# Idle matmuls ahead of the value scores of ten attention units

## Chip, cores and metric

The kernel runs on one Trainium2 chip (trn2) on 8 cores. Each core does the same program on its own stretch of the audio; nothing is exchanged between them. The metric is the device time in microseconds of the slowest core, lower is better.

## What is computed

A raw audio batch (8 rows of 120,000 samples) goes through seven strided convolutions, each with a layer norm over the channels and a GELU, then a last norm and a projection to 192 channels (`_L0_tok_ref`). On the tokens comes one attention layer and one feed-forward layer with experts, both with a residual. Cut to what the change touches, the attention is:

```python
qkv = xb @ w_qkv.T                                   # 12 heads of 16
scores0 = einsum('bhqd,bhkd->bhqk', q[:, :, :1], k) * scale
out0    = softmax(scores0) @ v                       # the first position: queries against keys
vn = v / max(norm(v), EPS)
scores_vv = einsum('bhqd,bhkd->bhqk', vn[:, :, 1:], vn) * scale
out_vv  = softmax(scores_vv) @ v                     # all others: values against values
out = concat([out0, out_vv]) @ w_proj.T + b_proj
```

Attention is over the 8 batch rows' worth of positions that share a group, so a group's scores are one 128 x 128 matrix per head.

## The kernel before

About four fifths of the time is the convolution tower. The part of interest is the one behind it, `tokens_part`, where a core has 3 groups (`GROUPS`) of 128 tokens (`TOK`), 12 heads, and 192 channels (`D`). Every engine has its own program there, written out by hand in the order in which it is to run; they meet in semaphores (`S[...]`), and `pe.wait_ge(S["x"], n)` holds everything behind it on that engine.

The value scores are computed in 12 units (`UNITS_VV`), each with three heads of one group. For unit n:

- TensorE (`vv_scores(n)`, line 1506) does three matmuls of 64 contraction rows by 128 columns, one per head, into one of four PSUM banks, `VV_BANKS[n % 4]`. Even units read rows 0 to 63 of the turned values, odd units rows 64 to 127. Units 0 to 3 wait for the turned values (`vt_v`, `vt_s`); from unit 4 on a unit waits until the one four before it has left its bank (`p_low`, n - 3).
- ScalarE takes the exponential twice, once into the f16 weights (`weights_turned_high`, line 1693, `p_high_a`) and once in place in the bank (line 1694, `ex`). For units 5 and 9 (`VV_VECTOR`) it does the second alone, and VectorE makes the f16 copy (line 1856).
- VectorE subtracts the two into `weights_turned_low` (`split_unit`, line 1858), which raises `p_low` and frees the bank.

Between the units TensorE does other work of fixed places: `query_scores` behind units 3 and 4 (`QS_AT`, lines 1472 and 1476), a projection `again` behind units 4, 6 and 7 (`AGAIN_AT`, lines 1425 to 1452), and `query_weights_turn` behind units 7, 8 and 9 (`QT_AT`, lines 1514 and 1515). The last of these waits for ScalarE's exponential of the query scores (line 1698, `ex0`), which waits for VectorE (line 1871). VectorE's `query_weights_low` (line 1863, `p0_low`) makes the low part of the turned query weights.

Behind the last unit TensorE mixes values by weights: `mix(g)` (lines 1523 to 1525) is 36 matmuls of 17 columns for each group, and it waits for the group's units (`p_low` 4, 8, 12) and for all of `p0_low`. VectorE divides by the sums (`mixed_over_sum`, lines 1878 and 1879), TensorE turns the result (`mixed_turn`, lines 1544 and 1545), ScalarE and VectorE split it into halves (lines 1708, 1709, 1894, 1895), TensorE multiplies by the output projection (`out_proj`, lines 1552 to 1557, 15 matmuls of 192 columns), and VectorE takes the norm's statistics (lines 1911 and 1913). Gate and experts follow.

The kernel already has idle matmuls elsewhere: `keep_warm(count)` (line 1389) issues `count` matmuls of 128 x 128 weights by 512 columns of f16 on convolution weights, into bank 7, and nobody reads them. None stands among the units or the mixes; one call of 6 (`FILL["experts norm"]`) stands behind `out_proj`.

Of the kernel before, what the change touches and what calls it, by code (L numbers as in the profile page):

```python
# [18 lines left out]
CH = 128  # L19
# [14 lines left out]
COLS = 512  # L34
# [1237 lines left out]
NORMED_BANKS = ((0, 1), (2, 3))  # L1272

VV_VECTOR = (5, 9)
FAR = float(2.0 ** 100)
EXPERTS, INTER = 8, 128
NFE = EXPERTS + 1
# [13 lines left out]
def tokens_part(nc, keep, wt, out, S, link, out_left):  # L1291
# [3 lines left out]
    with ctx:  # L1295
# [3 lines left out]
        B = [ctx.enter_context(nc.psum_tensor(f"bank{k}", [128, COLS], f32)) for k in range(8)]  # L1299
# [57 lines left out]
        def high_weights_count(n):  # L1357

            return sum((u in VV_VECTOR) == (n in VV_VECTOR) for u in range(n + 1))

        def unit_scores(n):
            return B[VV_BANKS[n % len(VV_BANKS)]][:, 0:NTOK].rearrange("p (c q) -> p c q", c=CHUNKS)[:, :, GPOS:]

        def unit_weights(part, n):
            g, half, third = UNITS_VV[n]
            return P[part][:, g, 6 * third + half:6 * third + 6:2, GPOS:]

        def g_cols(g):
            return slice(g * TOK, (g + 1) * TOK)
# [15 lines left out]
        def _(pe):  # L1385
# [12 lines left out]
            for g in range(GROUPS):  # L1398
                k = 0
                for tap in range(TAPS[6]):  # L1400
                    c = 257 + 2 * TOK * g + tap
                    for part, w in ((0, WH), (0, WL), (1, WH)):
                        last = nc.tensor.matmul(B[0][:, g_cols(g)], H5[:, part, c:c + 2 * TOK - 1:2], w[:, 14 + tap, :],
                                                start=(k == 0), stop=(k == 5))
# [55 lines left out]
            for g in range(GROUPS):  # L1460
                for c in range(CHUNKS):
                    n = g * CHUNKS + c
# [31 lines left out]
            def vv_scores(n):  # L1494

                g, half, third = UNITS_VV[n]
                bank = VV_BANKS[n % len(VV_BANKS)]
                rows = slice(VSLOT * half, VSLOT * (half + 1))
                if n < len(VV_BANKS):
                    pe.wait_ge(S["vt_v"], 4)  # L1500
                    pe.wait_ge(S["vt_s"], 2 if n >= 2 else 1)
                else:
                    pe.wait_ge(S["p_low"], n - len(VV_BANKS) + 1)
                for k in range(3):
                    c = 3 * third + k
                    last = nc.tensor.matmul(B[bank][:, k * TOK:(k + 1) * TOK], VT[0][rows, c, g_cols(g)], VT[1][rows, c, g_cols(g)],
                                            start=True, stop=True)
                last.then_inc(S["vv"], 1)
# [19 lines left out]
            for n in range(len(UNITS_VV)):  # L1528
                vv_scores(n)
                for k, chunks in enumerate(((0, 1), (2,))):  # L1530
                    if n == QS_AT[k]:
                        pe.wait_ge(S["qb"], CHUNK)
                        query_scores(QUERY_BANKS[k], chunks)
                if n in AGAIN_AT:
                    again(AGAIN_AT.index(n))
                if n in QT_AT:
                    query_weights_turn(QT_AT.index(n))
# [39 lines left out]
            for g in range(GROUPS):  # L1577
                c = g_cols(g)
# [52 lines left out]
        def _(act):  # L1631
# [58 lines left out]
            for n in range(len(UNITS_VV)):  # L1690
                act.wait_ge(S["vv"], n + 1)
                if n not in VV_VECTOR:
                    A(unit_weights(0, n), unit_scores(n), ACT.Exp, scale=0.25).then_inc(S["p_high_a"], 1)  # L1693
# [38 lines left out]
        def _(dve):  # L1732
# [120 lines left out]
            def split_unit(n):  # L1853
                dve.wait_ge(S["ex"], n + 1)
                if n in VV_VECTOR:
                    v.tensor_copy(unit_weights(0, n), unit_scores(n)).then_inc(S["p_high"], 1)
                dve.wait_ge(S["p_high" if n in VV_VECTOR else "p_high_a"], high_weights_count(n))
                v.tensor_tensor(unit_weights(1, n), unit_scores(n), unit_weights(0, n), ALU.subtract).then_inc(S["p_low"], 1)  # L1858
# [209 lines left out]
def layout(inputs):  # L2068
# [32 lines left out]
    for j in range(GPOS):  # L2101
        near_l[j, j::GPOS] = FAR
        near_r[j, j::GPOS] = 1.0
    near_l[GPOS], near_r[GPOS] = -FAR, 1.0

# [33 lines left out]
```

## Time and profile before

| | |
|---|---|
| median of 3 runs | 256.91 us (256.78 to 257.26) |
| span of the profiled execution, slowest core (core 2) | 256.0 us |
| spans of the cores | 253.2 to 256.0 us |
| TensorE busy, of the span | 91% |
| VectorE busy | 80% |
| ScalarE busy | 64% |
| GpSimd busy | 55% |

The span is counted from the first to the last instruction; no time of its own is kept for the profiled execution, and the runs' median lies 0.9 us over its span. TensorE's busy share counts a matmul until its result is out, and matmuls overlap, so a busy TensorE is not one at its peak. The profile cuts the span into 40 slices of 6.4 us; the row PEclk gives the clock that TensorE was granted in each, in tenths of full speed (9 is 90% or more).

### The profile page before, as it was taken

What the parts mean: (1) busy time and instruction counts of PE and PEld (TensorE: products, weight loads), DVE (VectorE), ACT (ScalarE), POOL (GpSimd) and SP (SyncE); (2) the same over time, 40 slices, a digit from 0 to 9 for tenths busy, and PEclk for the clock granted to TensorE, in tenths of its full rate; (3) what the DMA queues carried; (4) which work ended last, traced back from release to release, by engine and by line L of the source; (5) the groups of instructions that cost most, each with busy time, mean ns of one, the idle gap of its engine ahead of it and who ended that gap; (6) DMA issues with size and microseconds to landing.
All of it is one profiled execution on the core that took longest, in us unless ns stands there. A gap on an engine that the chain in (4) does not pass through costs nothing. (4 is left out here: it accounts for less than half of the span.)

```text
span 256.0 us, 7081 instructions; the slowest of 8 cores (253.2 to 256.0 us)
## 1 busy us (share of the span) xinstructions
PE 233.6 (91%) x2663; PEld 180.1 (70%) x2663; DVE 205.9 (80%) x701; ACT 163.7 (64%) x309; POOL 141.8 (55%) x166
## 2 busy tenths in 40 slices
PE   8698989999899999999998999799998997979994
PEld 3246858987898999899977997464444674746663
DVE  2658988999897998899875998977568968867975
ACT  2108697499478949877895763558165697645440
POOL 3414779569848958786886744393970050003341
PEclk9869999999999999999999999999999998589999
DMA  4601140013014003001700000000000000000001
GB/s 108 175 8 41 46 136 2 32 45 118 16 35 123 23 22 115 1 3 41 213 3 4 4 3 0 3 1 0 0 3 0 3 1 1 4 3 0 0 3 46
DMA packets 7554, 8.86 MB, mean 35 GB/s; under 512 B 1909, under 2 KB 6208, under 8 KB 7520
## 3 DMA queue, kind: packets, MB, share of 16 engines
q1 hardware_dynamic: 7326, 8.25, 11.1%
q8 instruction: 21, 0.34, 0.6%
q10 hardware_dynamic: 194, 0.16, 0.4%
q14 instruction: 13, 0.11, 0.1%
HBM read 6.76 MB, written 0.29 MB: 28 GB/s over the span
## 5 line engine op out<-in xcount | busy, mean ns | idle before, releaser
L443 POOL TENSOR_TENSOR act<-gelu,act 128x512 f16<-128x512 f32 (+2 forms) x91 | 94.8, 1050 | 44.0 <-ACT act L407 33.1
L615 PE MATMUL Y<-conv_w_high,act 128*128 128x128 f16 x1104 | 103.9, 219 | 4.5 <-POOL act L443 3.6
L615 PE MATMUL Y<-conv_w_low,act 128*128 128x128 f16 x552 | 95.9, 219 | 0.0
L615 PEld LDWEIGHTS Y<-conv_w_high,act 128*128 128x128 f16 x1104 | 87.4, 98 | 9.0 <-POOL act L443 5.7
L1091 ACT ACTIVATE gelu<-E,ident_and_gains,gain_scaled 128x512 f32<-128x512 f32 (+2 forms) x91 | 68.2, 756 | 39.6 <-PE E L659 20.3
L615 PEld LDWEIGHTS Y<-conv_w_low,act 128*128 128x128 f16 x552 | 54.1, 98 | 4.1 <-issue 0.7
L407 ACT ACTIVATE act<-gelu 128x512 f16<-128x512 f32 (+2 forms) x81 | 48.8, 610 | 0.8 <-POOL act L435 0.6
L877 DVE BATCH_NORM_STATS2 stats<-Y 128x6 f32<-128x256 f32 x96 | 36.4, 419 | 6.1 <-PE Y L615 5.7
L637 PE MATMUL E<-ident_and_gains,scaled 128*128 128x128 f32 x186 | 28.7, 276 | 2.8 <-DVE scaled L893 2.2
L893 DVE TENSOR_TENSOR scaled<-Y,rsqrt_g 128x512 f32<-128x512 f32 (+3 forms) x49 | 30.6, 658 | 0.8
L2010 POOL TENSOR_TENSOR hidden_low<-hidden,hidden_high 128x384 f16<-128x384 f32 x9 | 8.4, 931 | 34.5 <-ACT hidden_high L1729 34.5
L637 PEld LDWEIGHTS E<-ident_and_gains,scaled 128*128 128x128 f32 x186 | 20.5, 141 | 7.3 <-DVE scaled L893 4.7
L659 PE MATMUL E<-windows_stacked,w_stacked 120*128 120x512 f16 x44 | 16.8, 381 | 0.8 <-ACT gelu L1091 0.8
L665 PE MATMUL Y<-conv_w_high 128*128 128x512 f16 (+1 forms) x64 | 14.7, 369 | 0.0
L1091 ACT ACTIVATE E<-E,ident_and_gains,gain_scaled 128x512 f32<-128x512 f32 (+2 forms) x9 | 5.1, 595 | 11.8 <-PE E L637 11.8
L1729 ACT ACTIVATE hidden_high<-hidden 128x384 f16<-128x384 f32 x9 | 4.7, 523 | 9.5 <-DVE hidden L1925 9.5
L532 PE MATMUL Y<-idle_work 128*128 128x512 f16 x22 | 9.7, 587 | 1.2 <-DVE idle_work L814 1.2
L665 PEld LDWEIGHTS Y<-conv_w_high 128*128 128x128 f16 x64 | 6.1, 99 | 5.7 <-issue 0.5
L1389 PE MATMUL bank<-conv_w_high 128*128 128x512 f16 x40 | 9.8, 385 | 0.0
L2000 POOL TENSOR_TENSOR values_and_one<-values_as_they_come,attn_scale 128x576 f32<-128x576 f32 x1 | 1.1, 1146 | 13.3 <-DVE values_normed_halves L1848 13.3
L1934 DVE SCALAR_TENSOR_TENSOR resid<-bank,cw,resid 128x192 f32<-128x192 f32 x24 | 8.3, 410 | 0.2
L1858 DVE TENSOR_TENSOR weights_turned_low<-bank,weights_turned_high 128x336 f16<-128x336 f32 x12 | 5.9, 504 | 2.6 <-ACT bank L1694 2.6
(425 smaller groups left out, 439.8 us busy)
## 6 DMA issues: line engine op xcount, KB each, us to landing
windows_stacked<-windows_high_low SPq DMA_DIRECT2D x33, 40.0 KB
raw<-in_w SPq DMA_DIRECT2D x6, 192.0 KB, 2.6
raw<-in_w SPq DMA_DIRECT2D x12, 96.0 KB, 2.7
windows<-in_x SPq DMA_DIRECT2D x22, 40.0 KB
raw<-in_w SPq DMA_DIRECT2D x3, 288.0 KB, 3.3
conv_w<-in_wconv SPq DMA_DIRECT2D x1, 640.0 KB, 6.0
conv_w<-in_wconv SPq DMA_DIRECT2D x2, 192.0 KB, 5.0
w_qkv<-in_wqkv SPq DMA_DIRECT2D x1, 288.0 KB
```

The source lines that it names most:

```text
L407: ins = nc.scalar.activation(dst, src, ACT.Copy)
L443: ins = ops.tensor_tensor(act_cols(layer, 1, col, cols, s), gelu_place(u, n)[:, c:c + cols], act_cols(layer, 0, col, cols, s), ALU.subtract)
L532: nc.tensor.matmul(Y[0][:, 0:4, :].rearrange("p t c -> p (t c)"), idle[:, 0:128], idle[:], start=True, stop=True)
L615: last = nc.tensor.matmul(Y[YPAIR[g]][:, n, :], src[:, part, c:c + 255:2], wt_part[:, w + tap, :], start=(k == 0), stop=(k == 3 * taps - 1))
L637: last = nc.tensor.transpose(E[bank_of(u, n)][:, t * 128:t * 128 + 128], T[YPAIR[g]][:, place, :], ident[:])
L659: nc.tensor.matmul(E[bank_of(u, n)][:], W0P[:, c % 4, :], S[:, c // 4, :], start=True, stop=True)\
L665: nc.tensor.matmul(dst, WH[:, 0, :], WH[:, 0:tiles, :].rearrange("p t c -> p (t c)"), start=True, stop=True)
L877: made = nc.vector.bn_stats(stats[:, p, :], pair)
L893: nc.vector.tensor_tensor(T[YPAIR[g]][:, p, :], Y[YPAIR[g]][:, p, :], group_root[g][5][:, p].unsqueeze(2).to_broadcast([128, len(places), ...
L1091: ins = nc.scalar.activation(gelu_place(u, n)[:, c:c + cols], E[bank_of(u, n)][:, c:c + cols], ACT.Gelu, scale=gain_s[:, layer:layer + 1], ...
L1389: nc.tensor.matmul(B[7][:], WH[:, 0, :], WH[:, 0:COLS // CH, :].rearrange("p t c -> p (t c)"), start=True, stop=True)
L2010: nc.gpsimd.tensor_tensor(UL[:, n, :], U[n % 2][:], UH[:, n, :], ALU.subtract).then_inc(S["hid_low"], 1)
```

## The change

A table `UNIT_FILL` gives a count for each of the 12 units. Behind the unit's wait and ahead of its three matmuls, `vv_scores` issues that many matmuls of the same form as `keep_warm`'s (128 x 128 weights, 512 columns of f16), into the bank that the unit then writes. The unit's own matmuls overwrite them (`start=True`). The counts add up to 20. Nothing else changes.

```diff
 VV_VECTOR = (5, 9)
+UNIT_FILL = (0, 0, 1, 1, 2, 1, 2, 2, 2, 3, 3, 3)
 FAR = float(2.0 ** 100)
...
                 else:
                     pe.wait_ge(S["p_low"], n - len(VV_BANKS) + 1)
+                for _ in range(UNIT_FILL[n]):
+                    nc.tensor.matmul(B[bank][:], WH[:, 0, :], WH[:, 0:COLS // CH, :].rearrange("p t c -> p (t c)"), start=True, stop=True)
                 for k in range(3):
                     c = 3 * third + k
                     last = nc.tensor.matmul(B[bank][:, k * TOK:(k + 1) * TOK], VT[0][rows, c, g_cols(g)], VT[1][rows, c, g_cols(g)],
```

## Rows read from the trace of the kernel before

**Rows 1.** The page: spans, granted clock in 40 slices, VectorE's subtraction in a unit.
```profile
span 256.0 us, 7081 instructions; the slowest of 8 cores (253.2 to 256.0 us)
...
PEclk9869999999999999999999999999999998589999
...
L1858 DVE TENSOR_TENSOR weights_turned_low<-bank,weights_turned_high 128x336 f16<-128x336 f32 x12 | 5.9, 504 | 2.6 <-ACT bank L1694 2.6
```

**Rows 2.** Stretches of core 2: busy time (instructions) of each engine, granted clock, DMA.
```profile
213.00:215.00 2.00, 0.83 (x8) 0.48 (x8) 1.93 (x5) 1.41 (x5) 0.00 (x0) 1.00 0.00 0
...
221.00:225.00 4.00, 4.00 (x31) 3.14 (x29) 2.86 (x9) 1.29 (x6) 0.00 (x0) 0.50 0.00 0
```

**Rows 3.** The chain that ended last, core 2: start, duration, what.
```profile
216.01 0.37 ACT weights_turned_high L1693
216.38 0.34 ACT bank L1694
...
217.25 0.85 DVE weights_turned_low L1863 x3
```

**Rows 4.** TensorE in order of time, core 2: start, duration, instruction, idle before it.
```profile
207.74 0.99 PE L1506 MATMUL bank<-values_turned 64*128 64x128 f16 x12 [0.45 <-DVE values_turned L1851]
208.66 0.33 PE L1472 MATMUL bank<-same_position_right,same_position_left 17*128 17x384 bf16 x1
...
211.86 0.35 PE L1506 MATMUL bank<-values_turned 64*128 64x128 f16 x6
...
212.66 0.34 PE L1506 MATMUL bank<-values_turned 64*128 64x128 f16 x3
...
213.27 0.25 PE L1452 MATMUL bank<-bias_rows,ones 128*128 128x192 f16 x1
214.69 0.33 PE L1514 MATMUL bank<-ident_and_gains,query_scores 128*128 128x128 f32 x1 [1.17 <-ACT query_scores L1698]
...
218.23 0.17 PE L1523 MATMUL bank<-values_high_low,weights_turned_high 128*128 128x17 f16 x1 [0.93 <-DVE weights_turned_low L1863]
```

**Rows 5.** TensorE in order of time on core 0, still at full clock there.
```profile
212.45 0.33 PE L1514 MATMUL bank<-ident_and_gains,query_scores 128*128 128x128 f32 x1 [1.17 <-ACT query_scores L1698]
...
213.98 0.88 PE L1506 MATMUL bank<-values_turned 64*128 64x128 f16 x6
```

**Rows 6.** Line 1389 on core 2: duration in ns (min/median/max) of one; three in time; weight loads.
```profile
L1389 PE MATMUL bank<-conv_w_high x40: 379/379/604, 188.1 to 228.6; 128*128 128x512 f16 x40
...
228.12 0.81 PE L1389 MATMUL bank<-conv_w_high 128*128 128x512 f16 x3
...
228.02 0.42 PEld L1389 LDWEIGHTS bank<-conv_w_high 128*128 128x128 f16 x3
```

**Rows 7.** TensorE, core 2: end of the mixes, what follows, and the gate.
```profile
221.12 0.45 PE L1544 MATMUL bank<-ident_and_gains,mixed 128*128 128x128 f32 x1
...
229.93 0.18 PE L1580 MATMUL bank<-w_gatea_high,y_high 128*128 128x8 f16 x1 [0.99 <-DVE y_rest L1908]
...
230.29 0.17 PE L1584 MATMUL bank<-w_gateb_low,y_rest 128*128 128x8 f16 x1
```

**Rows 8.** VectorE in order of time behind the mixes, core 2.
```profile
221.57 0.36 DVE L1879 TENSOR_TENSOR mixed<-bank,one_over_sum 128x192 f32<-128x192 f32 x1
222.28 0.29 DVE L1894 TENSOR_TENSOR mixed_turned_low<-bank,mixed_turned_high 128x128 f16<-128x128 f32 x1 [0.36 <-ACT mixed_turned_rest L1709]
...
223.88 0.28 DVE L1895 TENSOR_TENSOR mixed_turned_rest<-bank,mixed_turned_rest 64x128 f16<-64x128 f32 x1
224.45 0.57 DVE L1911 BATCH_NORM_STATS2 tstats<-bank 128x6 f32<-128x384 f32 x1 [0.28 <-PE bank L1557]
225.32 0.57 DVE L1913 BATCH_NORM_STATS2 tstats<-bank 128x6 f32<-128x384 f32 x1 [0.30 <-PE bank L1557]
```

**Rows 9.** Core 0: its first mix matmul, and VectorE's last statistics.
```profile
215.99 0.17 PE L1523 MATMUL bank<-values_high_low,weights_turned_high 128*128 128x17 f16 x1 [1.13 <-DVE weights_turned_low L1863]
...
222.56 0.56 DVE L1913 BATCH_NORM_STATS2 tstats<-bank 128x6 f32<-128x384 f32 x1
```

## The prediction

> **What bounds the kernel now.** I read the page first, for the granted clock in 40 slices, because the change adds work that nobody reads and can pay only through TensorE's clock. Behind the start there is one dip, in slices 34 to 36 [rows 1]. The stretches of core 2, the slowest, place it: full clock (1.00, the 2.4 GHz level) from 213 to 215, half (0.50, 1.2 GHz) throughout 221 to 225; ahead of the fall TensorE was busy 0.83 us of 2 [rows 2]. Those are the attention units, their mixes and the output projection: the places where the change works.
>
> Then the chain of waits, to see who sets the end in there. Among the units it runs through ScalarE and VectorE: two exponentials per unit on ScalarE (0.37 and 0.34 from one to the next), and VectorE's `query_weights_low` at 217.25 [rows 3]. TensorE waits for them: 1.17 us idle for the exponential of the query scores, ahead of the first `query_weights_turn` at 214.69, and 0.93 us ahead of the first mix matmul at 218.23 [rows 4]. From 218.23 on the chain is TensorE's mixes and then its turns and `out_proj`. So there are two parts: until 218.23 TensorE has room and idle matmuls in the gaps are free until the room is used up; from 218.23 on, whatever delays the mixes delays the end, and TensorE's clock counts.
>
> **Term 1: how much room TensorE has.** It does its units in order, so I pack its work at full clock and compare with 218.23. From the first query score at 208.66 to the last matmul of `again` at 213.27 the timeline names no idle time; with one issue slot of 0.08 behind it that is 4.69 us. What follows (three `query_weights_turn`, units 8 to 11) is seen at full clock on core 0: 212.45 to 213.98 and then unit 10, three matmuls, 0.17 more to their last issue, 1.70 us; the row's six matmuls hold unit 11 too, apart, so another 0.2 [rows 5]. 208.66 + 4.69 + 1.90 = 215.25. The mixes start at 218.23, so the room is 2.98 us, the half-clock slowness of the last units included.
>
> **Term 2: what the 20 idle matmuls cost.** The same form behind the expert norm: three take 0.81 us until the last is out; one lasts 0.379, so they start (0.81 - 0.379) / 2 = 0.216 us apart, and their weight loads, three in 0.42, go on underneath [rows 6]. 20 x 0.216 = 4.32 us. All are ahead of the mixes on TensorE's queue and none is in an engine's shadow except through the room of term 1: 4.32 - 2.98 = 1.34 us too much.
>
> **Term 3: the pairs that they split.** Units 5 and 6 stand next to each other and use different halves of the rows: six matmuls last 0.35 us, as long as the 0.34 of unit 7's three [rows 4]. They run at the same time. With two idle matmuls between them they can't; the second costs the slot of a unit alone, 212.66 to the next matmul, 0.27. Units 2 and 3 (part of the 12 matmuls in 0.99) are a second such pair, and unit 10 and 11 would have been nearly one now that their bank is long free: 2 x 0.27, and 0.2 for unit 2's own change of row halves and for units 10 and 11 together. I take 0.75. Lower end 0 (the idle matmul hides the change over), upper end 1.15 (three pairs at 0.27 and a slot of 0.1 at three changes more).
>
> So the mixes start 1.34 + 0.75 = 2.1 us later, at 220.3; between 1.3 and 2.5. ScalarE and VectorE, which bounded the units, wait for TensorE instead from about unit 7 on. They aren't late for the mixes: behind unit 11's scores come two exponentials of ScalarE, 0.37 and 0.34, and 0.50 of VectorE [rows 1, 3], with the last results' way about 1.4 us, while the third mix is 1.93 us behind the first (72 matmuls at the pace below). `p0_low` is due after the third `query_weights_turn`, which has six idle matmuls and two units behind it, 1.7 us, against two ScalarE and VectorE steps. No DMA and no other queue is touched.
>
> **Term 4: what the clock gives back.** With 4.32 us more of full-width work TensorE has no gap left from 208 to 220, so I expect no fall among the units. Then, if the clock holds to the end of `out_proj`: the mixes themselves gain nothing. They run at 26.8 ns a matmul at half clock (108 from 218.23 to 221.12), and the gate's at full clock, of 8 columns, at 25.7 (229.93 to 230.29 for 14) [rows 4, 7]. Behind the mixes, counted from their end at 221.12: VectorE's first `mixed_low` starts at +1.16 and the six last until 224.16, 1.88 us; the last statistics wait for TensorE's last projection and start at 225.32, +4.20 [rows 7, 8]. At full clock the first `mixed_low` would be ready when VectorE is through with the third division, +0.81 + 0.03; six of them to +2.72; the projections (0.08 apart for 0.16) have kept up, and VectorE does the first statistics in 0.57 and the last from about +3.31. That is 0.89 us less on core 2. Core 0, whose clock came back halfway through `out_proj`, has 222.56 - 215.99 = 6.57 us from mixes to last statistics, core 2 7.09 [rows 8, 9]: half of it is already there, so 0.37 less on such a core. Bounds 0 and 0.9. I take 0.9, as core 2 sets the time and the others end up to 2.8 us before it [rows 1].
>
> **Sum**: +1.34 +0.75 -0.89 = +1.2 us on the span of 256.0 us: 257.2. The median of the runs shown is 256.91, 0.9 above this span, and I put the difference on it: 258.1 us.
>
> A rule of the Trainium skill would make it dearer. The profile shows the weight loads of the idle matmuls underneath them, 0.14 us each in the group, while the matmuls keep 0.216 us [rows 6]. The skill's "TensorE: Matmul & The Clock Gate", Part 3, "The mechanism", says a weight load overlaps with a running matmul only where the two use different rows of the array; by it each of the 20 full-height loads would stand bare and the sum would be about 261. The row speaks against it here.
>
> **Rivals.**
>
> *The clock falls in the mixes.* They are 108 matmuls of 17 columns, 2.9 us in which the array does little, and VectorE's division, the copies and the subtractions then make TensorE wait between turns and `out_proj`. For it: the clock was half on core 2 through the same work and stayed there until 225 [rows 2]; the idle matmuls are all ahead of it. Against: the fall came after 2 us at 0.83 busy, not in the mixes. Cores differ in when it falls, so it may hit some only, and the slowest counts. Then term 4 is lost: +2.1, 259.0 us. Chance 0.30.
>
> *The mixes gain by the clock.* If their 26.8 ns are array time at half clock rather than issue, full clock halves 2.9 us. Then -1.44 more: 256.7 us, not slower. It decides from 15.6 ns a matmul down (1.2 / 108 = 11 ns off). Against it: the gate's 25.7 ns at full clock with even fewer columns. For it: the weights are loaded 128 wide at each. Chance 0.08.
>
> *The idle matmuls fit.* If TensorE's room were 4.3 us rather than 3 (they issue at 0.155 us or the packing is looser than my reading), only term 4 is left: 256.0 us. No row shows so short a one. Chance 0.05.
>
> *The clock falls among the units all the same.* Idle matmuls then take 0.43 each; with the last 13 at that price +2.8 more, 261.8 us. Against it: TensorE would have no gap. Chance 0.04.
>
> *The weight loads stand bare*: 20 x 0.14 = 2.8 us more, 260.9 us; chance 0.03.
>
> The forecast, clock kept and mixes late, has 0.50; its own range is 257.3 to 258.5 (terms 2 and 3 at 1.34 to 2.5, less 0.9).
>
> **How the numbers follow.** A change under 0.2%, 0.5 us, can't be told from none here. The range of 257.2 to 259.3 holds the forecast and the first rival, 0.8. Slower: forecast but for its low edge, first, fourth and fifth rival: 0.83. Same: second rival and the low edge: 0.12. Faster: the third, 0.05.
>
> **What will show it.** Mix start: about 12.6 us after the first unit's scores instead of 10.5 (207.74 to 218.23), on every core, with no idle time ahead of it. The idle matmuls 0.216 us apart, granted clock 1.00 from 213 to 220. ScalarE waiting for TensorE's scores from unit 8 on. Mix start to last statistics 6.2 us with the clock kept, about 7 without; mixes at 26 ns apiece either way. Wrong: if the mixes start less than 1 us later (terms 1 or 2), if their pace falls under 20 ns (second rival), or if TensorE drops to half within the units.

## The result and the profile after

| | before | changed |
|---|---|---|
| median of 4 runs | 256.85 us (255.8 to 257.26) | 259.98 us (258.88 to 261.07) |
| ratio | | 1.010, 95% interval 1.0056 to 1.0143 |
| spans of the cores, profiled execution | 253.2 to 256.0 us | 255.6 to 256.9 us |

Slower by 1%. The direction was forecast; 258.1 was too low, and 259.98 lies above the range, which ended at 259.3. One execution of the kernel before, on the chip of the last experiments, took 273.27 us with two cores far behind at a lower clock, and is left out of the ratio there.

The page of the changed kernel: the dip of the clock behind slice 30 is gone from the slowest core.

```profile
span 256.9 us, 7121 instructions; the slowest of 8 cores (255.6 to 256.9 us)
PE 237.6 (93%) x2683; PEld 181.1 (71%) x2683; DVE 207.1 (81%) x701; ACT 164.6 (64%) x309; POOL 141.8 (55%) x166
...
PEclk9797999999999999999999999999999999999999
```

TensorE in order of time on that core (core 3), the answer to [rows 4]; the idle matmuls are line 1506, the units' line 1509, the mixes begin at line 1526.

```profile
206.44 0.43 PE L1509 MATMUL bank<-values_turned 64*128 64x128 f16 x6 [0.45 <-DVE values_turned L1854]
...
211.80 0.38 PE L1506 MATMUL bank<-conv_w_high 128*128 128x512 f16 x1
212.11 0.34 PE L1509 MATMUL bank<-values_turned 64*128 64x128 f16 x3
212.38 0.60 PE L1506 MATMUL bank<-conv_w_high 128*128 128x512 f16 x2
212.92 0.34 PE L1509 MATMUL bank<-values_turned 64*128 64x128 f16 x3
...
214.75 0.25 PE L1453 MATMUL bank<-bias_rows,ones 128*128 128x192 f16 x1
214.84 0.27 PE L1517 MATMUL bank<-ident_and_gains,query_scores 128*128 128x128 f32 x1
215.04 0.27 PE L1518 MATMUL bank<-ident_and_gains,query_scores 64*128 64x64 f32 x1
215.24 0.61 PE L1506 MATMUL bank<-conv_w_high 128*128 128x512 f16 x2
...
220.05 0.18 PE L1526 MATMUL bank<-values_high_low,weights_turned_high 128*128 128x17 f16 x1
```

No row between the first and the last names idle time. The 1.17 us ahead of the first `query_weights_turn` and the 0.93 us ahead of the mixes [rows 4] are filled, and more than filled: from the first unit's scores to the first mix it is 220.05 - 206.44 = 13.61 us instead of 10.49. Read also how units 5 and 6 stand now: each has three matmuls at a time of its own (212.11 and 212.92, 0.81 apart), where before six ran in 0.35. One idle matmul takes 211.80 to 212.11, 0.31 us, two take 0.54: 0.216 each and 0.1 once more. Between unit 5's last matmul and the next idle one lies another 0.1 (212.11 to 212.38 for three matmuls that start 0.06 apart, 0.17 in all).

ScalarE, which set the pace of the units before, waits for TensorE's scores (same core; the idle time in brackets is that ahead of the instruction):

```profile
214.52 0.45 ACT L1696 ACTIVATE weights_turned_high<-bank 128x336 f16<-128x336 f32 x1 [0.43 <-PE bank L1509]
...
216.16 0.45 ACT L1696 ACTIVATE weights_turned_high<-bank 128x336 f16<-128x336 f32 x1 [0.84 <-PE bank L1509]
...
219.13 0.45 ACT L1696 ACTIVATE weights_turned_high<-bank 128x336 f16<-128x336 f32 x1 [0.35 <-PE bank L1509]
```

Stretches of two cores of the changed kernel, the answer to [rows 2] (columns as there). Core 3 keeps the full clock to the end of the output projection; on core 1 it falls behind the mixes:

```profile
208.00:220.00 12.00, 12.00 (x86) 6.21 (x84) 8.63 (x20) 8.16 (x22) 0.00 (x0) 1.00 0.01 3
220.00:223.00 3.00, 3.00 (x113) 2.96 (x111) 2.09 (x7) 2.28 (x4) 0.00 (x0) 1.00 0.00 0
223.00:226.00 3.00, 2.55 (x22) 1.59 (x21) 2.67 (x9) 1.19 (x6) 0.00 (x0) 1.00 0.02 5
```

```profile
218.00:221.00 3.00, 3.00 (x109) 2.83 (x109) 2.26 (x7) 2.50 (x5) 0.00 (x0) 1.00 0.00 0
221.00:222.00 1.00, 0.77 (x15) 0.51 (x11) 0.59 (x2) 0.46 (x3) 0.00 (x0) 0.83 0.06 16
222.00:225.00 3.00, 3.00 (x18) 2.70 (x19) 2.29 (x7) 0.73 (x4) 0.00 (x0) 0.50 0.00 0
```

VectorE's last statistics on the same two cores, core 3 first, the answer to [rows 8]. On core 3 they follow the statistics before them; on core 1 they wait for the projections:

```profile
225.62 0.57 DVE L1914 BATCH_NORM_STATS2 tstats<-bank 128x6 f32<-128x384 f32 x1
226.22 0.56 DVE L1916 BATCH_NORM_STATS2 tstats<-bank 128x6 f32<-128x384 f32 x1
```

```profile
224.27 0.57 DVE L1914 BATCH_NORM_STATS2 tstats<-bank 128x6 f32<-128x384 f32 x1 [0.39 <-PE bank L1560]
225.14 0.57 DVE L1916 BATCH_NORM_STATS2 tstats<-bank 128x6 f32<-128x384 f32 x1 [0.30 <-PE bank L1560]
```

Differences of such start times, taken on all 8 cores, cut the time behind the tower into pieces that hardly vary (us):

| piece | before | changed |
|---|---|---|
| first unit's scores to first mix | 10.49 to 10.51 | 13.60 to 13.61 |
| first mix to first `mixed_turn` | 2.88 | 2.74 |
| from there to the last statistics | 3.68, 3.69; 4.02, 4.04; 4.20 on four | 3.43 on four; 4.04 to 4.06 on four |
| last statistics to the end | 30.66 to 30.73 | 30.64 to 30.68 |
| sum | 47.8 to 48.3 | 50.4 to 51.1 |

The sums' means are 48.1 and 50.75: +2.7 us, or 1.0%; the medians of the runs lie 3.1 apart. What lies ahead of the first unit differs from core to core and from execution to execution (204.5 to 207.7 us here), and goes with the clock in the first 25 us: in the changed kernel's execution the three cores whose clock never fell there began their units at 204.5 to 204.8, the other five at 205.3 to 206.4. The change touches nothing in that stretch.

### The profile page after: what moved, and what is told of

Same layout as the page of the kernel before. It is cut to its first block and busy times, and to the rows that moved or that the text cites. A ratio compares the mean times of both kernels' runs of the same rounds, so it can differ in the third digit from the quotient of the medians.

```text
span 256.9 us, 7121 instructions; the slowest of 8 cores (255.6 to 256.9 us)
## 1 busy us (share of the span) xinstructions
PE 237.6 (93%) x2683; PEld 181.1 (71%) x2683; DVE 207.1 (81%) x701; ACT 164.6 (64%) x309; POOL 141.8 (55%) x166
## 5 line engine op out<-in xcount | busy, mean ns | idle before, releaser
L615 PE MATMUL Y<-conv_w_high,act 128*128 128x128 f16 x1104 | 105.1, 220 | 4.1 <-POOL act L443 3.6
L615 PE MATMUL Y<-conv_w_low,act 128*128 128x128 f16 x552 | 97.0, 220 | 0.0
L615 PEld LDWEIGHTS Y<-conv_w_high,act 128*128 128x128 f16 x1104 | 88.3, 99 | 8.3 <-POOL act L443 5.7
L532 PE MATMUL Y<-idle_work 128*128 128x512 f16 x22 | 8.9, 544 | 1.2 <-DVE idle_work L814 1.2
```

Source lines behind the costliest of these rows:

```text
L532: nc.tensor.matmul(Y[0][:, 0:4, :].rearrange("p t c -> p (t c)"), idle[:, 0:128], idle[:], start=True, stop=True)
L615: last = nc.tensor.matmul(Y[YPAIR[g]][:, n, :], src[:, part, c:c + 255:2], wt_part[:, w + tap, :], start=(k == 0), stop=(k == 3 * taps - 1))
```

## The experiments

Theory A: the extra 1.8 us is a fixed cost of the groups of idle matmuls, for going from the units' half-height work to full-height work and back, and for pairs split. The rivals are a cost for each matmul above its 0.216, and a cost for the bank or the weight loads. Unless said otherwise, numbers are from the first unit's scores to the first mix, and all 8 cores agree within 0.02 us. The room is the prediction's 2.98 us. Each of these kernels but the last has one time only, and little is read from it: 256.99 (one in each), 257.79 (half height), 260.81 (units 8 to 11) and 256.78 (in the gaps) against 256.70 for the kernel before; 259.28 (seven groups), 259.29 and 257.44 (first and second gap alone) against 258.29.

**One idle matmul in each of the ten groups**

```diff
-UNIT_FILL = (0, 0, 1, 1, 2, 1, 2, 2, 2, 3, 3, 3)
+UNIT_FILL = (0, 0, 1, 1, 1, 1, 1, 1, 1, 1, 1, 1)
```

> One idle matmul instead of one to three ahead of each of the same ten units, 10 in all. Theory A (each group of idle matmuls costs 0.216 us per matmul plus a fixed 0.17 us on average for going from work on 64 rows to work on 128 and back, 1.7 us over ten groups): 2.16 + 1.7 - 2.95 of room = 0.9, so first unit to first mix takes 11.4 us (before 10.5, changed 13.6). Rival B (the extra goes with the number of idle matmuls, 0.3 us each in all): 10 x 0.3 = 3.0 just fills the room, 10.5 to 10.6 us.

Measured: 11.45 us. The fixed part is 0.95 + 2.98 - 2.16 = 1.77 us; of the changed kernel it is 3.11 + 2.98 - 4.32 = 1.77. Ten idle matmuls more in as many groups cost 13.61 - 11.45 = 2.16 us, 0.216 each, whatever the room is: Rival B has fallen. (That the two fixed parts are equal says the same thing once more; it doesn't test the room.) The clock held through the units on every core and fell later on all eight: behind the mixes on seven (4.00 to 4.06 us to the last statistics), within them on one, where it rose early (3.68).

**Seven groups instead of ten, 20 idle matmuls**

```diff
-UNIT_FILL = (0, 0, 1, 1, 2, 1, 2, 2, 2, 3, 3, 3)
+UNIT_FILL = (0, 0, 2, 0, 3, 3, 0, 3, 3, 3, 3, 0)
```

> The same 20 idle matmuls of full height, put together so that units 3, 6 and 11 have none: (0, 0, 2, 0, 3, 3, 0, 3, 3, 3, 3, 0). Theory A (every switch between full-height and half-height work costs about 0.1 us, and a split pair its overlap): groups 2-3, 5-6 and 10-11 are paid once, the fixed cost falls from 1.75 to about 1.0, first unit to first mix 12.8 to 12.9 us. Rival B' (a cost for each idle matmul above its 0.216 us): 20 are still there, it stays at 13.6.

Measured: 12.51 us, more gained than Theory A had it; the fixed part is 2.01 + 2.98 - 4.32 = 0.67. The three pairs run as one again (core 3 of this kernel):

```profile
206.09 0.59 PE L1506 MATMUL bank<-conv_w_high 128*128 128x512 f16 x2
206.62 0.35 PE L1509 MATMUL bank<-values_turned 64*128 64x128 f16 x6
...
210.76 0.81 PE L1506 MATMUL bank<-conv_w_high 128*128 128x512 f16 x3
211.50 0.35 PE L1509 MATMUL bank<-values_turned 64*128 64x128 f16 x6
```

Each joined pair took 1.1 / 3 = 0.37 us off: the slot of a unit alone, 0.27 [rows 4], and one change more. Part came back later: the mixes took 3.14 to 3.16 us instead of 2.74, since the third now waited for unit 11's weights (core 3: VectorE done with them at 220.20, the third mix begun at 220.30, 0.43 behind the second's last matmul). Net the kernel's piece is 0.7 us shorter than the changed one's.

**Idle matmuls of half height**

```diff
-nc.tensor.matmul(B[bank][:], WH[:, 0, :], WH[:, 0:COLS // CH, :].rearrange(...), start=True, stop=True)
+nc.tensor.matmul(B[bank][:], WH[rows, 0, :], WH[rows, 0:COLS // CH, :].rearrange(...), start=True, stop=True)
```

> The same 20 idle matmuls in the same banks, but each with 64 contraction rows, the same half as its unit's. Theory A (the fixed cost is the change between 64 and 128 rows): most of it goes, first unit to first mix 12.0 to 12.6 us. Rival C (the cost comes from writing the unit's own bank just before it, or from the extra weight loads): it stays at 13.6 us. The clock: if half-height matmuls keep it as well, it stays at 1.00 from the units to the mixes on every core.

Measured: 11.05 us. Same count, same banks, as many weight loads: 2.56 of the 3.11 us are gone, more than the fixed part, so the bank is not the cause. The loads are of half height here too and this run alone doesn't clear them, but full-height ones cost nothing of their own in the two kernels above (0.216 us for each matmul more; 1.1 us less with all 20 still there). With that Rival C has fallen. The rest of the gain goes with an overlap that full height does not have: an idle matmul on one half runs beside the unit on the other (core 1 of this kernel; the starts interleave):

```profile
211.72 0.40 PE L1506 MATMUL bank<-conv_w_high 64*128 64x512 f16 x2
211.94 0.22 PE L1509 MATMUL bank<-values_turned 64*128 64x128 f16 x1
211.96 0.38 PE L1506 MATMUL bank<-conv_w_high 64*128 64x512 f16 x1
212.00 0.50 PE L1509 MATMUL bank<-values_turned 64*128 64x128 f16 x5
```

The clock stayed at full through the units and mixes on all cores here too; behind them it fell on four, as in the changed kernel (3.95 to 4.06 us to the last statistics; 3.43 on the other four). Full height wasn't needed for that.

**Only the groups ahead of units 8 to 11**

```diff
-UNIT_FILL = (0, 0, 1, 1, 2, 1, 2, 2, 2, 3, 3, 3)
+UNIT_FILL = (0, 0, 0, 0, 0, 0, 0, 0, 2, 3, 3, 3)
```

> Idle matmuls ahead of units 8 to 11 alone (2, 3, 3, 3). With the clock kept: 11 x 0.216 + 0.86 of changes = 3.24 against 2.95 of room, first unit to first mix 10.8 us. The clock before fell between 213.3 and 215.9, on three cores ahead of where these idle matmuls begin: there it should fall again, the idle matmuls then take 0.43 each, and those cores need 12.5 to 13.5 us. If the early idle matmuls don't matter for the clock, all cores show 10.8.

Measured: 12.22 to 12.23 us on five cores, 15.08, 15.09 and 15.62 on three; the single time was 260.81 us against 256.70 for the kernel before. The 10.8 was a miss, by a slip: the idle time ahead of the first `query_weights_turn` is over before these groups begin, so of the 2.98 us of room only some 1.65 count (core 0 before: 211.12 to 212.45 idle). With 1.65 these four groups have a fixed part of 1.73 + 1.65 - 2.38 = 1.0 us, over half of the 1.77 of all ten groups. That the clock fell again on three cores was expected; it cost them more than was expected. On the other five the late idle matmuls were enough to keep it. Core 0 of this kernel, whose clock fell at 213.3: two idle matmuls at full clock, then three at half:

```profile
212.15 0.33 PE L1517 MATMUL bank<-ident_and_gains,query_scores 128*128 128x128 f32 x1 [1.17 <-ACT query_scores L1701]
...
212.62 0.61 PE L1506 MATMUL bank<-conv_w_high 128*128 128x512 f16 x2
213.16 0.41 PE L1509 MATMUL bank<-values_turned 64*128 64x128 f16 x3
...
214.20 1.46 PE L1506 MATMUL bank<-conv_w_high 128*128 128x512 f16 x3
215.59 0.50 PE L1509 MATMUL bank<-values_turned 64*128 64x128 f16 x3
```

So idle matmuls that come too late for the clock are the worst: three in 1.46 us, where three at full clock take 0.81 [rows 6].

**In TensorE's gaps instead of ahead of the units**

`UNIT_FILL` is gone; 5 idle matmuls stand ahead of the first `query_weights_turn` and 4 ahead of the mixes, in bank 3, which is free then:

```diff
+                if n == QT_AT[0]:
+                    pe.wait_ge(S["p_low"], 5)
+                    idle(5)
                 if n in QT_AT:
                     query_weights_turn(QT_AT.index(n))
+            pe.wait_ge(S["p_low"], 9)
+            idle(4)
             mix(0)
```

> No idle matmuls ahead of units; 5 ahead of the first query_weights_turn (1.08 us for 1.2 of idle time) and 4 ahead of the mixes (0.86 for 1.1 or more), in a bank that is free. If the room is what the prediction read, first unit to first mix stays at 10.5 us. Clock kept until the mixes on all or nearly all cores; mixes 2.74 instead of 2.88 us; mixes' end to last statistics 3.4 us where the clock holds through the mixes and 4.05 where it falls in them.

Measured: 10.49 to 10.51 us on all cores, mixes 2.72 or 2.73, then 3.43 or 3.44 on all eight: the clock stayed up behind the tower until the last work of the experts. The pieces add up to 47.3 us (47.4 on core 0), 0.3 to 1.0 less than on the same cores before. The single time, 256.78 us against 256.70, shows nothing of it: the first units began between 205.1 and 207.6 us. Core 3 of this kernel, TensorE (idle matmuls are line 1531) and the stretches:

```profile
210.78 1.24 PE L1531 MATMUL bank<-conv_w_high 128*128 128x512 f16 x5
212.11 0.33 PE L1515 MATMUL bank<-ident_and_gains,query_scores 128*128 128x128 f32 x1
...
214.73 1.04 PE L1531 MATMUL bank<-conv_w_high 128*128 128x512 f16 x4 [0.37 <-DVE weights_turned_low L1868]
215.65 0.17 PE L1524 MATMUL bank<-values_high_low,weights_turned_high 128*128 128x17 f16 x1
```

```profile
205.00:215.00 10.00, 9.22 (x84) 5.77 (x85) 7.35 (x17) 8.49 (x24) 1.44 (x2) 1.00 0.00 1
215.00:218.00 3.00, 3.00 (x98) 2.53 (x97) 2.90 (x10) 2.97 (x7) 0.00 (x0) 1.00 0.03 8
218.00:222.00 4.00, 3.56 (x45) 2.37 (x42) 3.42 (x11) 1.25 (x7) 0.00 (x0) 1.00 0.01 4
```

**Each gap alone** (the same kernel with `idle(5)` or `idle(4)` left out)

> Only the 5 idle matmuls ahead of the first query_weights_turn. First unit to first mix 10.5 us. The gap ahead of the mixes stays idle, and the mixes follow: if both idle time and mixes count against the clock, it falls in the mixes or just behind them on about half of the cores (mixes' end to last statistics 4.05 there, 3.43 on the others); if the first gap was all that mattered, on none.

Measured, first gap alone: 10.50 us, and the clock held through the units, but fell in the mixes on all eight cores (mixes of 2.79 to 2.88 us), with 4.20 us to the last statistics on seven and 3.68 on one. More cores than expected. With the second gap filled as well it fell within the mixes on none, neither in the execution above nor in the profiled one further down (where two cores lost it earlier), so the second gap matters for the clock in the mixes.

> Only the 4 idle matmuls ahead of the mixes. The clock should fall as before, between 213 and 216, on most cores; there the 4 take 0.43 us each, 1.7 us for 1.1 of idle time, so first unit to first mix 10.5 us where the clock is kept and 10.9 to 11.2 where it fell; end of mixes to last statistics 3.7 to 4.2.

Measured, second gap alone: on six cores the clock fell among the units as before, and there the piece took 11.25 or 11.26 us, a little more than expected; on the other two it was 10.49 and 10.50. Core 0 of this kernel: four idle matmuls in 1.89 us at half clock, where they took 1.04 above:

```profile
212.80 0.30 PE L1515 MATMUL bank<-ident_and_gains,query_scores 128*128 128x128 f32 x1 [1.26 <-ACT query_scores L1708]
...
215.33 1.89 PE L1531 MATMUL bank<-conv_w_high 128*128 128x512 f16 x4
```

**Both gaps, timed**

> The version with 5 and 4 idle matmuls in the two gaps, timed. Units 10.5 us as before, mixes 0.14 us shorter, mixes' end to last statistics 3.43 against 3.68 to 4.20: 0.4 to 0.9 us off every core's part behind the tower, so ratio 0.996 to 0.998. A rival, that the start of the kernel, which differs by up to 3 us between cores and runs, covers it: ratio 1.000 within its interval. Either way every core shows 47.3 us from its first unit to the end, before 47.8 to 48.3.

Measured: ratio 0.9922, interval 0.990 to 0.9945: 256.41 us (6 runs) against 258.29 us for the kernel before on the same chip. That is at least twice what was expected, and more than the pieces gave. In the profiled execution six cores had 47.3 to 47.8 us behind their first unit; two had the clock fall at 215.5 all the same, among the last units, took 11.12 and 10.89 us to the first mix and had 48.1 and 48.3 in all. That every core would show 47.3 was a miss. The mean over the cores is 48.1 us before, 47.6 here and 47.3 in the execution above: 0.5 to 0.8 us of the 1.9. Over all cores of all these executions the span is 1.1 us shorter (mean 253.4 for 254.5), and the slowest core's 2.0: 253.8 to 254.8 for 255.5 to 257.2, as this kernel's cores also lie closer together. Why, stays open: no instruction ahead of the first unit is changed.

## Why the prediction failed

- **Bound** (TensorE has room until the mixes, none after): right. With nine idle matmuls that fit the two gaps nothing is late (10.50 us); ten more in the same groups are paid in full (11.45 to 13.61).
- **Term 1**, 2.98 us of room: nothing contradicts it. The experiments fix only the difference of fixed part and room (1.21 us less than the room); the room itself is a reading of the timeline, good to 0.15 us, as the table below shows. But it is two gaps and not one: the first is over before the groups of units 8 to 11 begin.
- **Term 2**, 20 x 0.216: right (0.54 for two and 0.75 for three, with 0.1 each for the change; ten more cost 2.16), weight loads underneath; the rival of bare weight loads did not happen. One load lasts 0.098 us in the trace; the 0.14 of the prediction is a third of a group's 0.42, so its price for that rival was too high as well. The prediction cited one sentence of the Trainium skill's "TensorE: Matmul & The Clock Gate", Part 3, "The mechanism", by which a load overlaps only where the rows differ; this trace, with full-height loads under full-height matmuls 0.216 us apart, doesn't bear that sentence out. The same section also lets a load run ahead into a background weight buffer; the trace is in accord with that, though no run here shows the buffer itself.
- **Term 3**, "I take 0.75 ... upper end 1.15": this is the step that failed. It measured 1.77. The mechanism was named, units on half the rows in pairs, and the slot of 0.27 for a split pair was right; but the change of height was charged at a few places only. Taken place by place, changed kernel against before at full clock (core 3 of the one, core 0 of the other), each idle matmul at 0.216:

| idle matmuls ahead of unit | cost beyond 0.216 each, us |
|---|---|
| 2 and 3 (a pair) | 0.36 |
| 4 | 0.11 |
| 5 and 6 (a pair) | 0.37 |
| 7 | 0.00 |
| 8 | 0.21 |
| 9 | 0.31 |
| 10 and 11 (taken as a pair like 5 and 6) | 0.57 |

The sum, 1.9, is about 0.15 above 1.77, as it takes units 10 and 11 for a full pair and the first transpose without the 0.06 it needs behind a wait; the room is larger by the same. Unit 7 shows that a group as such costs nothing: it stands between full-height matmuls, so both changes were paid before too (0.45 us from the last matmul of one `again` to the first of the next, with two idle matmuls 0.88). The groups behind `query_weights_turn` are the ones that were missed, 1.1 us of the 1.9, as the kernel with groups ahead of units 8 to 11 alone shows too. The turn's second transpose is of 64 rows, and before, the unit began beside it or 0.11 behind it; with a full-height matmul between, both changes are paid. Unit 9, before (core 0) and changed (core 3):

```profile
213.08 0.33 PE L1514 MATMUL bank<-ident_and_gains,query_scores 128*128 128x128 f32 x1
213.34 0.27 PE L1515 MATMUL bank<-ident_and_gains,query_scores 64*128 64x64 f32 x1
213.34 0.34 PE L1506 MATMUL bank<-values_turned 64*128 64x128 f16 x3
213.61 0.33 PE L1514 MATMUL bank<-ident_and_gains,query_scores 128*128 128x128 f32 x1
```

```profile
216.05 0.33 PE L1517 MATMUL bank<-ident_and_gains,query_scores 128*128 128x128 f32 x1
216.31 0.27 PE L1518 MATMUL bank<-ident_and_gains,query_scores 64*128 64x64 f32 x1
216.51 0.82 PE L1506 MATMUL bank<-conv_w_high 128*128 128x512 f16 x3
217.27 0.34 PE L1509 MATMUL bank<-values_turned 64*128 64x128 f16 x3
217.53 0.33 PE L1517 MATMUL bank<-ident_and_gains,query_scores 128*128 128x128 f32 x1
```

From transpose to transpose 0.53 us became 1.48, of which the three idle matmuls are 0.65.

- So the mixes were to be 2.1 us late and were 3.11. The upper end of the forecast's own range, 258.5, fell with that.
- **Term 4**, 0.89 us given back: right on the four cores that kept the clock, 2.74 + 3.43 = 6.17 us from mixes to last statistics, forecast 6.2. But it was taken from core 2 alone, one of the four slowest there (4.20). Over all cores the clock gave back 0.43 us: 0.29 behind the mixes (mean 3.74 for 4.03) and 0.14 in them (25.4 ns a matmul instead of 26.8), where the prediction had put nothing; that is the second rival at a tenth of its size. So this term was 0.46 too good, the smaller part of the miss: +1.2 forecast, 1.02 more by term 3 and 0.46 by term 4, +2.7 measured.
- **First rival**, the clock falls in the mixes: it happened in a milder form on four cores of eight, just behind the mixes, and the forecast on the other four. It costs 0.6 us there (4.05 for 3.43). Its 259.0 lay nearer to the 259.98 than the forecast's 258.1, but with the same term 3 it was too low as well. The fourth rival (fall among the units) did not happen in this kernel.
- **The anchor**: I held the span of 256.0 against the runs' 256.91, a difference of 0.9. Wherever an execution's time and its own slowest span are both known, they are 1.8 to 2.4 apart, mostly 2.0 (258.88 and 256.9; 256.45 and 254.4). By that the profiled execution of before, with core 2 late by 2 us at its first unit, was, as an estimate, one of about 258 us, not of 256.9. The forecast was a difference and did not hang on it, but "core 2 sets the time" did: any core can.

Sum with the measured sizes: 4.32 + 1.77 - 2.98 - 0.14, and behind the mixes -0.77 where the clock was kept against the slowest cores of before (3.43 for 4.20), -0.15 where it fell: +2.2 to +2.8 us.

## What to carry over

Idle matmuls can keep the clock (two cores of eight lost it all the same in one execution), but only those in TensorE's own idle time are free: put them where the timeline names idle time, as many as fit, not ahead of every piece of work. Before putting anything between two matmuls, look at which rows of the array its neighbours use: neighbours on different halves run at the same time, and a full-height matmul between them costs the overlap and two changes of 0.1 us. Between neighbours of full height a half-height piece has its changes to pay anyway, and an idle matmul beside it adds only its own time. Fill late rather than never only if the clock is still up: once it has fallen, each idle matmul costs double.

## What the runs showed of the hardware

- A unit of 64 rows next to work of 128 rows costs about 0.1 us at each side, and two neighbours on different halves run within one's time: 0.37 us per pair in all (seven groups against ten).
- Idle matmuls on 64 rows held the clock through units and mixes on all eight cores, and 20 of them delayed the mixes by 0.55 us where 20 of full height took 3.11.
- In the kernel before, the clock fell on every core 0.5 to 3.2 us behind the end of the 1.2 us gap ahead of the first `query_weights_turn`: on six among units 8 to 11, on two in the second gap, ahead of the mixes. Five idle matmuls there moved the fall into the mixes on all eight cores; four more ahead of the mixes took it away on all eight in one execution and on five of eight in another.
- The mixes, 108 matmuls of 17 columns, run at 25.4 ns each at full clock and 26.8 at half: half the clock lengthens them by 5%.
